# Attention and mixture block on one core: the place of the first score pair in TensorE's order

**Trace summary.** One profiled execution on the slowest core, in us unless ns is written; L12 is line 12 of the kernel. 1 busy time (PEld: TensorE's weight loads), 2 busy tenths in 40 slices (PEclk: granted clock), 3 DMA queues, 4 the chain that ended last, 5 costly groups with the idle time before them and its releaser, 6 DMA issues.

```text
span 459.8 us, 8471 instructions
## 1 busy us (share of the span) xinstructions
PE 347.5 (76%) x2953; PEld 124.0 (27%) x2953; DVE 287.0 (62%) x831; ACT 286.9 (62%) x336; POOL 190.3 (41%) x186
## 2 busy tenths in 40 slices
PE   3986999999999999999999993200139999097740
PEld 2421222223222222222232221100036554043330
DVE  5759756867687668677775276798876664041100
ACT  5485999899999999999999992000005444024120
POOL 6207314524335236144341032000036888888664
PEclk9987999999999999999999997555557999679885
DMA  5500605115043052160340102400003465355322
GB/s 142 138 6 9 167 11 146 43 62 148 28 120 90 26 172 62 42 168 4 100 112 3 48 23 73 128 10 1 0 24 83 133 138 102 58 104 104 48 23 23
DMA packets 40720, 33.57 MB, mean 73 GB/s; under 512 B 4420, under 2 KB 38500, under 8 KB 40676
## 3 DMA queue, kind: packets, MB, share of 16 engines
q1 hardware_dynamic: 33812, 26.29, 20.0%
q0 software_dynamic: 6144, 6.43, 8.6%
q10 hardware_dynamic: 720, 0.27, 0.2%
HBM read 11.70 MB, written 8.52 MB: 44 GB/s over the span
## 4 chain that ended last, share of the span: by engine, by line
PE 37%; DVE 21%; POOL 15%; issue 13%; ACT 8%; DMA 3%; DVEq 1%; POOLq 1%; ACTq 0%
PE acc L1465 16%; PE acc L1451 9%; POOL out L720 8%; ACT probs L483 7%; PE acc L1355 5%; POOL qk_aug L706 4%; DVE qk_aug L1168 4%; DMA qk_aug<-h_rows,idx_in 2%; DVE nn L903 1%; DVE pv_sb L889 1%; DVE xhat L756 1%; PE acc L1360 1%; DVE st L761 1%; POOL rs L584 1%; POOL xg L592 1%
## 5 line engine op out<-in xcount | busy, mean ns | idle before, releaser
L483 ACT ACTIVATE probs<-acc 128x1024 f32<-128x1024 f32 x256 | 238.9, 1062 | 15.0 <-PE acc L1451 14.3
L1465 PE MATMUL acc<-probs,v_aug 128*32 128x512 f32 x1024 | 138.4, 613 | 10.1 <-DVE pv_sb L889 9.1
L1451 PE MATMUL acc<-qk_aug 64*128 64x512 bf16 x512 | 81.1, 389 | 2.9 <-DMA qk_aug<-shift 2.0
L706 POOL DMA_INDIRECT qk_aug<-h_rows,idx_in x32 | 36.7, 1146 | 63.2 <-issue 61.2
L720 POOL DMA_INDIRECT out<-qk_aug,idx_out x32 | 51.6, 1612 | 15.3 <-issue 9.1
L889 DVE STREAM_TRANSPOSE pv_sb<-acc 128x512 f32<-128x512 f32 x32 | 22.7, 710 | 25.7 <-PE acc L1465 25.5
L1465 PEld LDWEIGHTS acc<-probs,v_aug 128*32 128x32 f32 x1024 | 20.3, 108 | 62.3 <-issue 33.2
L1451 PEld LDWEIGHTS acc<-qk_aug 64*128 64x128 bf16 x512 | 16.7, 94 | 71.2 <-ACT probs L483 56.4
L530 ACT ACTIVATE qk_aug<-acc 128x256 f32<-128x256 f32 x2 | 0.8, 384 | 53.2 <-PE acc L1635 53.2
L602 POOL CAST q_part<-qf 128x512 bf16<-128x512 f32 x7 | 4.3, 611 | 70.4 <-DVE qf L788 70.4
L1650 PE MATMUL acc<-probs,qk_aug 128*128 128x512 f32 x56 | 29.4, 674 | 0.0
(11 more groups left out here) (186 smaller groups left out, 538.9 us busy)
## 6 DMA issues: line engine op xcount, KB each, us to landing
qk_aug<-q_part SPq DMA_DIRECT2D x48, 128.0 KB, 2.5
qk_aug<-k_part SPq DMA_DIRECT2D x48, 128.0 KB, 2.4
h_rows<-h2e SPq DMA_DIRECT2D x8, 528.0 KB, 3.0
qk_aug<-in_w SPq DMA_DIRECT2D x16, 256.0 KB, 3.4
x_in_sb<-in_x SPq DMA_DIRECT2D x8, 256.0 KB, 2.9
out<-x SPq DMA_DIRECT2D x8, 256.0 KB, 2.5
qk_aug<-h_rows,idx_in POOLq DMA_INDIRECT x32, 3.0
out<-qk_aug,idx_out POOLq DMA_INDIRECT x32, 3.4
```

The source lines that it names most:

```text
L483: nc.scalar.activation(probs[u % 4][:, 2 * half:2 * half + 2, :], pairs[(2 * g + half) % PAIRS], ACT.Exp).then_inc(s["exp_done"], 1)
L706: nc.gpsimd.indirect_dma_start(rows[q][:, c, :], None, h2_dram[:, :], bass.IndirectOffsetOnAxis(ap=idx_in[q][:, c:c + 1], axis=0)).then_in ...
L1451: ins = mm(pairs[pair % PAIRS][:, side, :], side_rows(k_aug[b.par], side, hp, slice(kt * P, (kt + 1) * P)), side_rows(q_aug[b.par], side, ...
L1465: ins = mm(pv_bank[32 * j:32 * j + VC, :], v_aug[b.par][:, kt, hg * HG + j, :], probs[u % 4][:, j, :], start=kt == 0, stop=kt == T - 1, sk ...
```

**Starting point.**

| what | value |
|---|---|
| time, median of 3 runs | 461.89 us (460.61 to 463.83) |
| profiled execution, its own time | 461.63 us |
| its span | 459.8 us |
| TensorE matmul (PE) busy | 347.5 us, 76% |
| ScalarE (ACT) busy | 286.9 us, 62% |
| VectorE (DVE) busy | 287.0 us, 62% |
| exponentials (L483) | 256, together 238.9 us, mean of one 1062 ns |
| ScalarE idle just before them | 15.0 us, of which 14.3 us ended by the scores (L1451) |

**Computes.**

```python
h = _layernorm(x) * (1 + ca) + sa
Q, K, V = heads(h @ Wq.T + bq), heads(h @ Wk.T + bk), heads(h @ Wv.T + bv)
scores = einsum('bhqd,bhkd->bhqk', Q, K) / sqrt(dk)
probs = softmax(scores)
intervened = probs.at[:, :, :, 0].set(0.0)
intervened = intervened / clip(intervened.sum(-1), 1e-9)
combined = probs + 0.5 * (intervened - probs)
x = x + ga * (einsum('bhqk,bhkd->bhqd', combined, V) @ Wo.T + bo)
h = _layernorm(x) * (1 + cb) + sb
x = x + gb * routed_ffn(h)      # 8 experts, top-k rows each
```

**Modification.** In the loop over units, the scores of the next unit's first pair move from the head of the iteration to its end, ahead of those of the second pair. Iteration u is then: the sum of unit u - 1, the piece, both score pairs of unit u + 1.

```diff
                 for u in range(UNITS):
                     nu = (b, u + 1) if u + 1 < UNITS else (nx, 0) if hn else None
-                    if nu:
-                        scores(*nu, 0)
                     if u > 0:
                         weigh(b, u - 1)
                     elif hp:
                         weigh(pv, UNITS - 1)
...
                     if hp and u == 13:
                         route(pv)
                     if nu:
+                        scores(*nu, 0)
                         scores(*nu, 1)
```

**Estimate beforehand.** ScalarE and TensorE were taken as both nearly full, with ScalarE left two exponentials of work. A loss of 1.4 us a batch gives 8.4 us over six full batches, plus at most 1 us at the ends: 470.5 us, range 465.5 to 474.5.

**After the run.** Run time went up by 2.0%.

The kernel takes 471.52 us (median of 4 runs, 470.66 to 473.03) against 462.19 us for the kernel before on the same chip (4 runs with the three known ahead of the prediction, 460.61 to 463.83). The ratio is 1.0205, with a 95% interval of 1.016 to 1.025: a loss clear of no change, and of about 2%. The profiled execution took 471.8 us and its span is 470.0 us, 10.2 us more than before.

The account below looks back on a forecast made before the run.

Parts of the forecast that it names:

- The loop of two exponentials: In piece units, sum start to exponential takes 1.86 us against 1.87 us queued, 0.13 us gone; pair 0.15 to 0.2 us late.
- TensorE's pitch rules elsewhere: Where TensorE did not wait for ScalarE, its 1.97 us pitch rules instead of 1.87 us; thirteen of sixteen units counted.
- The sum for a batch: ScalarE idles about 2.5 us a batch instead of 1.1 us, over piece units, transposes and VectorE waits: 1.4 us more.
- The two waits for VectorE: At the two waits for VectorE that cause today's gaps, ScalarE idles 0.6 us each per batch.
- The way to a faster time: Rival: sum and piece start 0.27 us earlier, both gaps shrink by that, 458.5 us; faster by over 1%: 0.05.
- The ends: The first and last attention batch together lose at most 1 us.
- Behind attention: The stage behind attention stays as it is.

**Why the prediction was right.**

The main cause of the loss: the first score pair of the next unit was put behind a sum that waits for the newest exponential, and behind the piece after that sum, so ScalarE had two exponentials of work left in place of three while the pair was on its way. In units with a piece ScalarE then waits for TensorE, in units without one TensorE waits for ScalarE (1.0 us a batch ahead of its sums, where before it had no such wait), and no reserve evens this out. The kernel went from 462.19 to 471.52 us. When the sums and pieces were made one unit older, with the pair still behind them, the kernel took 461.20 us; the old order with the same older sums and pieces took 461.21 us, and the kernel before, measured beside these two, 460.44 us. So it is neither the place in TensorE's list alone nor the work, but the place behind something that waits for ScalarE itself.

Point by point:

- **The time.** The prediction said 470.5 us, in a range from 465.5 to 474.5; measured were 471.52 us. The loss was forecast as 8.6 us and measured as 9.3 us between the medians.
- **The loop of two exponentials.** Forecast were 1.86 us from the start of a sum to the exponential of the pair behind its piece, with 1.87 us of work queued, of which 0.13 us are already gone, and a pair 0.15 to 0.2 us late (the three figures alone give 0.12 us). The mechanism is there, the lateness was put too low: from a sum at 139.68 us to the exponential at 141.60 us are 1.92 us, and that exponential came 0.25 us behind the pace of 0.93 us. Of these ScalarE stood still for 0.14 us; the other 0.11 us are overlap with the exponential ahead that was lost.
- **TensorE's pitch rules elsewhere.** Forecast was that in the other units with a piece ScalarE goes by TensorE's 1.97 us a unit, against its own 1.87; thirteen of sixteen units were counted so. Twelve have matmuls in their piece, and behind the thirteenth, a test of a flag, TensorE waited 0.17 us for ScalarE as it does behind units without a piece. After the change sums start at 129.87, 131.83 and 133.80 us, 1.96 to 1.97 us apart, and the exponentials of successive units at 129.82 and 131.79. The loop over two units takes as long as two such pitches, 3.93 us, so that the trace does not part the two there; before, ScalarE drew on its third exponential through the same pieces and ran 19 of them in 17.73 us.
- **The sum for a batch.** Forecast 1.4 us, measured 1.49 us (32.57 against 31.08 us). Its terms were less exact than their total, so that closeness is in part luck. As listed (six times 0.1 us, twice 0.3 us, twice 0.6 us) they make 2.4 us and not 2.5, so 1.3 us more than before. All of it was called idle time of ScalarE; in the batch its idle time grew only by 0.78 us (1.19 to 1.97), and 0.71 us went into busy time (29.89 to 30.60) as lost overlap. 0.3 us were given to each of the two transposes, and the trace shows idle times of 0.19 and 0.30 us there. The terms were added as if they stood alone, and they don't: with the new order in the units of the two transposes and the route only, a batch lost 0.80 us, where 0.7 had been expected, and with it in the eight units of projections 0.99 us, where the terms gave 0.6 to 0.8 us (up to 1.1 us if lateness is carried on). The two together exceed 1.49 us, so the terms overlap in part.
- **The two waits for VectorE.** Twice a batch TensorE waits for VectorE and ScalarE has a gap behind it. These gaps were forecast to go on at 0.6 us each, and they did: 0.58 and 0.58 us after the change, 0.55 and 0.58 us before. The way to a faster time, by which an earlier sum would shorten them, did not come.
- **The ends.** The first and last batch were given at most 1 us together, and that term was too small. ScalarE also does a small exponential for the feed-forward router (L492). From the first exponential of attention to the first one for the router, two exponentials into the third batch, the trace has 71.18 us after (25.61 to 96.79) and 69.28 us before (26.02 to 95.30), so 1.9 us for the first two batches, of which a full batch's 1.49 us is one part. The last batch holds two exponentials for the router, one near its start and one at its end; between them are 28.67 us after (259.45 to 288.12) and 27.55 us before (250.29 to 277.84), so 1.1 us. That makes some 1.5 us for the first and the last batch together, estimated from these numbers.
- **Behind attention.** Forecast unchanged: from the router exponential at the end of the last batch to the end of the span are 181.96 us before (459.8 - 277.84) and 181.88 us after (470.0 - 288.12).

The Trainium skill, "Perfetto Trace Analysis", section "Optimization Strategy", says that a gap which keeps coming back on the engine that ought to be saturated can mean too few buffers in SBUF or PSUM. The trace agrees in part: ScalarE's gaps of 0.19 to 0.58 us repeat in one full batch after another, yet the number of score pairs is three in the kernel of 462.19 us and in that of 471.52 us. What changed is how many of the three are filled while TensorE works on something else. Whether a fourth pair would make up for the new order was not run.

**What to carry to other kernels.**

When work of a producer is reordered, count what the consumer still has queued at the moment a buffer comes free, and set against it the whole path of the producer until that buffer is full again, with all that now stands ahead of the refill; here 1.87 us of queue, 0.13 us of it already used up, met a path of 1.92 us, and about 2% was lost without one instruction more. It matters above all whether what stands ahead waits for the consumer itself: a sum and a piece ahead of the refill cost nothing that could be measured once the sum depended on results one unit older (461.20 us). And whoever makes one stream older has to move all that shares another engine's list of instructions with it: the sums alone one unit older, with the pieces left in place, cost 39 to 42 us through waits on VectorE.

**What the runs showed of the hardware.**

A starving ScalarE need not look idle. In the kernel after the change its exponentials have a shorter mean (1037 against 1062 ns) and a longer busy time (242.9 against 238.9 us) for the same 256 instructions, since those that wait don't overlap the one ahead. Of the 10.2 us of lost span only 6.0 us appear as idle time before that group; another 4.0 us are in its busy time. It depends on where the waits fall: with the new order in the units of the two transposes and the route only, the group kept its 238.9 us of busy time, and the loss showed as idle time, 20.2 against 15.0 us.
